# Clearing the accumulators of two attention stages in eight steps among the first gathers

**Profiler page.** How to read it: one execution, slowest core, us unless ns; L and a number is a source line. 1 busy time by engine, 2 the same in 40 slices (tenths; PEclk the granted TensorE clock), 3 DMA queues, 4 the chain that set the end, 5 groups by cost and what they waited for, 6 DMA issues and landing times.

```text
span 4628.7 us, 66846 instructions
## 1 busy us (share of the span) xinstructions
PE 3168.4 (68%) x13461; PEld 2293.5 (50%) x13461; DVE 2628.1 (57%) x10115; ACT 1112.5 (24%) x2656; POOL 3162.8 (68%) x3271
## 2 busy tenths in 40 slices
PE   7967777777756666666546676767764667676776
PEld 3434444444434444444435565655653555565664
DVE  6534444444434555555536666767764657676776
ACT  3311222222200111111122232323332223332333
POOL 1057777777667777777677777777717777777771
PEclk8977888888855555555555565656675556565666
DMA  6633444444432222222222222222212222222222
GB/s 229 258 106 106 144 152 153 144 153 157 139 99 62 65 65 65 65 65 66 52 54 54 54 54 54 54 53 54 54 37 51 54 55 54 54 54 54 54 55 64
DMA packets 168509, 395.44 MB, mean 85 GB/s; under 512 B 57462, under 2 KB 92340, under 8 KB 150836
## 3 DMA queue, kind: packets, MB, share of 16 engines
q0 software_dynamic: 103616, 215.16, 20.0%
q10 hardware_dynamic: 37968, 103.60, 5.9%
q1 hardware_dynamic: 26532, 72.39, 4.2%
HBM read 229.57 MB, written 161.35 MB: 84 GB/s over the span
## 4 chain that ended last, share of the span: by engine, by line
PE 40%; DMA 15%; issue 14%; DVE 13%; POOL 11%; ACT 4%; DVEq 3%; ACTq 0%; SPq 0%; POOLq 0%
DMA Gr<-Ttab,GID 11%; PE B L1797 11%; PE B L1939 7%; POOL Gr L2056 7%; PE B L1697 7%; PE B L1759 4%; DVE AC L1114 3%; POOL Gr L2039 3%; DMA Gr<-Gtab,SRC 3%; DVE AC L927 2%; DVE Sr L1012 2%; PE B L1871 2%; PE B L1855 1%; ACT hold L1504 1%; DVEq L328 1%
## 5 line engine op out<-in xcount | busy, mean ns | idle before, releaser
L2056 POOL DMA_INDIRECT Gr<-Gtab,SRC x1660 | 1629.0, 981 | 601.3 <-issue 439.1
L2039 POOL DMA_INDIRECT Gr<-Ttab,GID x1564 | 1501.7, 960 | 620.2 <-PE B L1797 261.3
L1797 PE MATMUL B<-Gr,Sr 128*128 x3328 | 1007.3, 410 | 598.4 <-SPq L2072 328.9
L1797 PEld LDWEIGHTS B<-Gr,Sr 128*128 128x128 f32 x3328 | 733.3, 270 | 1070.0 <-issue 1064.7
L1939 PE MATMUL B<-Gr,Sr 128*128 128x136 f32 x3328 | 979.7, 436 | 152.4 <-DVE AC L1114 84.6
L1939 PEld LDWEIGHTS B<-Gr,Sr 128*128 128x128 f32 x3328 | 752.0, 295 | 230.8 <-DVE AC L1114 152.0
L927 DVE TENSOR_TENSOR AC<-AC,B 128x128 f32 x1664 | 475.8, 286 | 555.5 <-PE B L1797 493.3
L1114 DVE TENSOR_TENSOR AC<-AC,B 128x136 f32 x1664 | 481.6, 289 | 344.0 <-PE B L1939 225.9
L915 DVE TENSOR_SCALAR Sr<-iota,DL 128x128 f32<-128x128 f32 x1664 | 495.5, 300 | 22.1 <-issue 17.4
L1697 PE MATMUL B<-XW,hT 128*128 128x512 f32 x672 | 429.1, 728 | 1.8 <-ACT Sr L1330 0.5
L1012 DVE TENSOR_SCALAR Sr<-iota,DL 128x128 f32<-128x128 f32 x1664 | 368.8, 299 | 0.2
(11 more groups left out here) (288 smaller groups left out, 3050.3 us busy)
## 6 DMA issues: line engine op xcount, KB each, us to landing
Ttab<-Sr ACTq DMA_DIRECT2D x84, 1024.0 KB, 4.3
Ttab<-Sr SPq DMA_DIRECT2D x51, 1024.0 KB, 4.0
Gr<-Gtab,SRC POOLq DMA_INDIRECT x1660
Gr<-Ttab,GID POOLq DMA_INDIRECT x1564
Gtab<-Gr ACTq DMA_DIRECT2D x84, 66.0 KB
X1D<-Gr ACTq DMA_DIRECT2D x84, 64.0 KB
Gtab<-XW SPq DMA_DIRECT2D x7, 462.0 KB, 3.7
out<-Sr SPq DMA_DIRECT2D x12, 256.0 KB
```

The source lines that it names most:

```text
L1797: e.matmul(B[banks[s % len(banks)]][:, 0:P], selr(s), Gr[:, bass.ds(o, P)], start=True, stop=True).then_inc(slot_mm, 1)
L2039: e.indirect_dma_start(out=Gr[:, (sn + 1) % TG * P:((sn + 1) % TG + 1) * P], out_offset=None, in_=Tt[L][:, :], in_offset=bass.IndirectOffs ...
L2056: e.indirect_dma_start(out=Gr[:, (s % GR) * CW:(s % GR) * CW + 132], out_offset=None, in_=T2[L][0:NPAD][:, :], in_offset=bass.IndirectOffs ...
```

**Timings so far.**

| what | value |
| --- | --- |
| time, median of 3 runs | 4622.61 us (4621.14 to 4623.89) |
| time of the profiled execution | 4630.48 us |
| its span in the profile | 4628.7 us |
| busy share of TensorE, VectorE, ScalarE, GpSimd | 68%, 57%, 24%, 68% |
| gathers of the attention stages (L2056) | 1660, mean 981 ns, 1629.0 us busy |
| idle time of GpSimd before them | 601.3 us, 439.1 us of it issue |
| selections of the attention stages (L1012) | 1664, mean 299 ns |
| the clearing of AC (L995) | 2, each 5952 ns, at 2300.7 and 3467.3 us |

**Computes.**

```python
xw = (x @ W).reshape(n, H, FH)
al_s = einsum('nhf,hf->nh', xw, a_src); al_d = einsum('nhf,hf->nh', xw, a_dst)
e = leaky_relu(al_s[src] + al_d[dst], 0.2)          # one per edge (and per self loop) and head
ee = exp(e - segment_max(e, dst)[dst])
alpha = ee / segment_sum(ee, dst)[dst]
out = segment_sum(alpha[:, :, None] * xw[src], dst) + b
```

**Modification.** The clearing of `AC` is taken from the start of the stage into the first chunk's `prep`. It is cut into eight pieces of 884 columns. Before each piece VectorE waits until gather 0, 3, 6, ... 21 of the stage has landed, and after the piece it makes four selections of the first chunk, as before. What waited for the clearing now waits for its last piece.

```diff
-A3V = counted("a0 r0 a1 r1 a2 LL AC")
+A3V = counted("a0 r0 a1 r1 a2 LL AC0 AC1 AC2 AC3 AC4 AC5 AC6 AC7")
+ACP = 52 * CW // 8
...
             av(e.memset(LL[:, :], -BIG), "LL")
-            if L:
-                e.wait_ge(centred, 13 * L)
-            av(e.memset(AC[:, :], 0.0), "AC")
...
                 for k in range(12):
+                    if c == 0 and k < 8:
+
+                        wait_gather(e, 2 * NG + L * NGS + 3 * k)
+                        if L and k == 0:
+                            e.wait_ge(centred, 13 * L)
+                        av(e.memset(AC[:, k * ACP:(k + 1) * ACP], 0.0), f"AC{k}")
                     if k < 8:
...
-                    e.wait_ge(a3v.sem, a3v.at("AC", L))
+                    e.wait_ge(a3v.sem, a3v.at("AC7", L))
```

**After the run.** Change in run time: -0.42%.

The changed kernel takes 4604.19 us (median of 6 runs, 4598.31 to 4605.92), the kernel before 4622.23 us (median of 6, 4621.14 to 4625.23): a ratio of 0.9958, 95% interval 0.9948 to 0.9968, or 18.0 us less, between 15 and 24 us by the interval. The profiled execution of after took 4605.92 us, with a span of 4604.2 us; the two spans differ by 24.5 us, more than the medians, as the profiled execution before was 8 us above its median. About 2 us of the 24.5 lie ahead of the first attention stage, where nothing was changed (its first gather starts at 2294.44 us, before at 2296.44).

The account below looks back on a forecast made before the run. The prediction took GpSimd's gathers, issued one after another, to set the attention stages' pace. Excess of 21.1 us less 4.8 us for bursts gave 16.3 us; 4622.6 - 16.3 = 4606 us, between 4601 and 4616 us.

Parts of the forecast that it names:

- What was lost, 21.1 us: Start of both attention stages: one held gather each, exceeding a normal one by 11.6 and 9.5 us, 21.1 us together.
- All of it lies on the path: Attention stages: nearly the whole stage keeps GpSimd's gather pace, so the 21.1 us lost at the start reaches the end.
- What the eight bursts cost, 4.8 us: Gathers beside VectorE's clearing pieces and selections: 0.3 us allowed per burst, 2.4 us a stage, 4.8 us in all.
- The way to a slower kernel: Attention stages: every burst holds GpSimd throughout, 12.2 us a stage, each handover costs 0.3 us: 4628 us; slower by over 0.2%: 0.03.
- The reason for the hold: Start of attention stages: VectorE's clearing (5.95 us) and 32 selections (6.22 us), without a pause, held a gather for 12.56 us.

**Why the prediction was right.**

The main cause of the 18.0 us is that in each attention stage one gather on GpSimd was held up beside VectorE's clearing of `AC` and the selections behind it, and no longer is. It took 12.56 us in the first stage and 10.45 us in the second, the longest now take 1.34 and 1.00 us, and the time from a stage's first gather to ScalarE's first use of the gathered rows (the start-up of the stage) fell from 53.51 to 42.33 us and from 50.99 to 41.48 us, 20.7 us in all. The measured 18.0 us, with an interval of 15 to 24 us, holds that.

**What was lost, 21.1 us.** The forecast took the excess of the two held gathers over a normal one, 11.6 and 9.5 us. The start-ups became 11.2 and 9.5 us shorter: right.

**All of it lies on the path.** Right. In the profiled executions the stretch from the first stage's first gather to the second's became 11.35 us shorter (1172.67 to 1161.32 us), and the stretch from there to the end 11.15 us (1159.59 to 1148.44 us), so what each start-up saved is still there at its stage's end (in the second the stretch saved 1.6 us more than its start-up). ScalarE's copy still waits 7.79 and 7.58 us for landings. In five kernels with other orders of the same work the two start-ups were 10.9 to 20.9 us shorter than in the kernel before and the times 8.3 to 17.1 us, the two within 4 us of each other in each kernel.

**What the eight bursts cost, 4.8 us.** A burst is one piece of the clearing and the four selections behind it; the forecast allowed 0.3 us for each of the sixteen. This term was too large. The gathers beside the bursts took 0.6 us more than normal in the first stage, 0.38 us of it in one gather, and 0.2 us in the second: 0.8 us in all. The 0.3 us a burst shows only when the waits for gathers are taken out: then gathers beside VectorE's 12.6 us take some 1.28 us in place of 0.95, and, on the same chip, the two start-ups are 4.5 us longer than with the waits and the kernel takes 4608.01 us against 4603.24 us. With 0.8 us in place of 4.8 the sum gives 20.3 us in place of 16.3. The measured 18.0 us, 15 to 24 by its interval, lies between the two and can't tell them apart, so that 4606 us came so near to 4604.19 us says nothing for this term; the start-ups, 20.7 us shorter, speak for the larger sum.

**The way to a slower kernel**, each burst holding GpSimd for its whole length, did not come about: a burst of 1.5 us cost at most 0.38 us.

**The reason for the hold** was told too simply. The forecast read it as VectorE working for 12 us without a pause. Three orders of the same work, all without any wait for a gather, show that the order counts. Pieces of the clearing with four selections after each, 12.6 us without a pause, held no gather over 1.34 us. All 32 selections first and the whole clearing last held none over 1.09 us, and that kernel took 4604.03 us, 17.1 us less than the kernel before on the same chip, the whole gain within the noise. The clearing cut into eight but still ahead of all selections held a gather for 5.06 us in one stage and 7.23 us in the other, and took 4612.90 us, 8.3 us less, about half the gain.

In all seven stages traced in which 32 selections stood directly behind a clearing, a gather was held to the end of the selections or beyond. With one piece of 0.8 us ahead of the 32 selections gathers took 6.12 and 4.63 us; with the same selections ahead of that piece 1.07 us at most. In all five stages in which they stood elsewhere, or behind a pause of VectorE, no gather took over 1.09 us. That isn't the whole of it: with the clearing whole and only four selections directly behind it, one gather took 7.20 us in the first stage, most of it beside the clearing, and none over 1.21 us in the second. So with the clearing ahead of the selections it takes both parts of the change, as far as the runs show. The cut alone left gathers of 5.06 and 7.23 us, the selections in fours alone one of 7.20 us, and with both, without the waits, the longest took 1.34 us. The waits are worth another 4.5 us of start-up.

The Trainium skill, page "SBUF — State Buffer", section "SBUF: two separate sides", says that GpSimd, which writes the descriptors of its DMAs, is locked out while VectorE runs an operation in a two-port mode, which takes the ports that both share, and gives a block until VectorE's end plus about 115 ns. The trace agrees on the end: in both stages before, the held gather ended 0.12 us after the last selection (2312.88 against 2312.76 us, 3479.56 against 3479.44 us). Which mode the clearing or the selections ran in, no run shows. The same page says that the lock is kept for one instruction and taken by whoever starts first. The measurements differ: gathers were held across 32 selections that followed one another every 0.2 us (6.22 us in all), and the same selections, standing first, held none.

**What stays open.**

Why selections behind a clearing hold a gather, and selections behind the other small operations don't, no run shows. Nor is it settled when a hold begins. It began ahead of the selections, during the clearing or just as its row begins, in both stages before and in three other cases. But with the clearing last, and in two second stages where VectorE paused soon or directly after the clearing, gathers went on beside the whole of it. In the first stage of the run with a wait between clearing and selections three gathers of 0.95 us went on beside the clearing and the next, begun 2.5 us before its end, was held for 8.79 us. So the order doesn't explain everything, and whether it also counts at what moment a gather meets VectorE wasn't tested. Each kernel's holds were seen in one profiled execution; that they recur is told by the times alone. Another engine for the clearing wasn't tried.

**What to carry to other kernels.**

Where GpSimd issues the gathers that a stage waits for, look in the timeline for one that is many times longer than its neighbours, and for what VectorE did until just before its end. Before cutting work up or adding waits, try the order: here, putting the long clearing behind the selections gave the whole gain without either. And measure such a start-up span itself, from first gather to first use; it told 2 us apart in single executions, where times of whole runs of one kernel spread by 4 to 10 us.

**What was not expected of the hardware.**

- A hold depends on the order of VectorE's operations, and not only on how long it works: 12.6 us of alternating pieces and selections held no gather over 1.34 us, and 0.8 us of clearing ahead of 32 selections held one for 6.12 us.
- A hold ends with VectorE's row of work: six of the eight held gathers ended 0.12 or 0.13 us after the last selection, in four different kernels (before; clearing cut; wait between; one piece ahead), the other two 0.25 and 0.74 us after it.
- VectorE pays a little when it lets gathers in: the rows of 32 selections that held a gather took 6.22 to 6.24 us, those beside which gathers went on 6.34 to 6.50 us.
- The row of a long clearing shows less than it takes. The 7,072 columns have 5.95 us, but 1.42 us of "issue" stand ahead of them, 7.37 us together; the same columns in eight instructions back to back took 7.36 us, from the end of the operation ahead (2298.37 us) to the first selection (2305.73 us). So idle time ahead of a long instruction may be part of it.
